# Thirteen matmuls a pair that serve no result, beside the third layer's maxima and the copies after them

### What does this kernel compute?

```
# x: (16, 128, 256), ctx_2048: (16, 128, 256)
x = _L0_xattn_ref(x, ctx_2048, ...)      # 32 query heads, 8 key heads, width 8
x = _L1_xattn_ref(x, ..., ctx_2048, ...) # 16 heads of width 8 over 256 positions
x = _L2_xattn_ref(x, ctx_2048, ...)      # the third layer
x = _L3_xattn_ref(x, ctx_2048, ...)      # a recurrence over the tokens, then a feed-forward part

def _L2_xattn_ref(hidden_states, audio_kv, ...):
    a = _layer_norm(audio_kv, ln_gamma, ln_beta)
    Q = (hidden_states @ Wq.T).reshape(B, Tt, 16, 16).transpose(0, 2, 1, 3)
    K = (a @ Wk.T).reshape(B, Ta, 16, 16).transpose(0, 2, 1, 3)
    V = (a @ Wv.T).reshape(B, Ta, 16, 16).transpose(0, 2, 1, 3)
    scores = jnp.einsum('bhtd,bhsd->bhts', Q, K) * 16 ** -0.5
    attn = jax.nn.softmax(jnp.where(mask, scores, -inf), axis=-1)
    out = jnp.einsum('bhts,bhsd->bhtd', attn, V)
    return hidden_states + jnp.tanh(gate) * (out.reshape(B, Tt, D) @ Wo.T)
```

### What was edited?

A helper issues n bfloat16 matmuls of a 128x128 identity with 512 columns. Two of them are put ahead of each of the four groups of scores, into the bank that the group is about to fill, and five behind the 16 transposes, into bank 6. None of them signals anything, and nothing reads what they write.

```
+            def keep_busy(bank, n):
+                for _ in range(n):
+                    mm(PB[:, bank, :].rearrange("p (a b) -> p a b", b=P), IDB[:, :],
+                       IDB[:, None, :].broadcast_to([P, 4, P]), start=True, stop=True)
...
                     if m >= 2:
                         pe.wait_ge(sem["max_read2"], at(j, "max_read2", m - 1))
+                    keep_busy(bank, 2)
                     for k in range(4):
                         for r in range(2):
                             rows_ = slice(64 * r, 64 * r + K2)
...
                 for c in BOTH:
                     last = turn_packed(4 + c, QN2[:, c, :, :].rearrange("p a b -> p (a b)"))
                 last.then_inc(sem["scores2"], 1)
+                keep_busy(6, 5)
                 yield
```

### What did one profiled run look like?

How to read it: one execution, slowest core, us unless ns; L and a number is a source line. 1 busy time by engine, 2 the same in 40 slices (tenths; PEclk the granted TensorE clock), 3 DMA queues, 4 the chain that set the end, 5 groups by cost and what they waited for, 6 DMA issues and landing times. The chain is left out here.

```text
span 1384.5 us, 20363 instructions
## 1 busy us (share of the span) xinstructions
PE 1050.3 (76%) x8339; PEld 617.2 (45%) x8339; DVE 854.8 (62%) x1552; ACT 687.8 (50%) x996; POOL 222.2 (16%) x316
## 2 busy tenths in 40 slices
PE   3576778788778779787778878787888878777774
PEld 2232445355443545354444545345453545335433
DVE  5453636875487745975487745876478654874253
ACT  1725674456625665346625655356635555344112
POOL 0030004210132003210132002210032001320120
PEclk9976969896879859897889959797698978887676
DMA  6000000000000000000000000000000000000000
GB/s 205 24 10 9 1 20 14 9 1 28 5 17 2 9 20 14 9 1 9 24 11 9 1 28 14 9 0 9 24 10 9 1 9 1 1 1 8 1 0 8
DMA packets 25588, 20.27 MB, mean 15 GB/s; under 512 B 10676, under 2 KB 22420, under 8 KB 25239
## 3 DMA queue, kind: packets, MB, share of 16 engines
q1 hardware_dynamic: 25494, 18.97, 4.6%
HBM read 16.86 MB, written 2.10 MB: 14 GB/s over the span
## 5 line engine op out<-in xcount | busy, mean ns | idle before, releaser
L1298 DVE TENSOR_REDUCE NM<-PB 128x4 f32<-128x1024 f32 (+1 forms) x192 | 224.5, 1217 | 103.5 <-PE PB L501 96.0
L872 ACT ACTIVATE PROB<-PB 128x1024 f32<-128x1024 f32 x192 | 186.5, 1023 | 46.8 <-PE PB L576 42.1
L1222 POOL TENSOR_TENSOR A<-A,RR 128x512 f32<-128x512 f32 x64 | 81.5, 1274 | 256.8 <-DVE A L1634 256.8
L391 PE MATMUL PB<-IDH,QN 128*128 128x128 f16 x768 | 69.5, 253 | 51.4 <-DVE QN L1535 19.0
L567 PE MATMUL PB<-KT,QT 25*128 25x256 f16 x512 | 60.3, 333 | 57.9 <-DVE NM L1298 48.3
L1200 POOL TENSOR_TENSOR RSTD<-VE,NHALF 128x2 f32<-128x2 f32 x16 | 11.2, 698 | 579.4 <-DVE VE L1568 579.4
L1634 DVE TENSOR_TENSOR_SCAN A<-WS,A 128x512 f32<-128x512 f32 x64 | 99.2, 1550 | 2.2
L851 ACT ACTIVATE PB<-M 128x1024 f32<-128x1024 f32 x64 | 64.3, 1021 | 46.4 <-DVE NM L1298 39.5
L391 PEld LDWEIGHTS PB<-IDH,QN 128*128 128x128 f16 x768 | 57.2, 115 | 67.0 <-DVE KN L1370 21.6
L584 PE MATMUL PB<-PROB,V 128*32 128x256 f32 x1024 | 70.8, 395 | 10.3 <-DVE EX L1468 9.9
L797 PE MATMUL PB<-VT,SREP 128*128 128x512 f32 x128 | 73.4, 665 | 4.4 <-DVE A L1631 3.8
(11 more groups left out here) (228 smaller groups left out, 2211.9 us busy)
## 6 DMA issues: line engine op xcount, KB each, us to landing
CXT<-in_turned SPq DMA_DIRECT2D x8, 512.0 KB, 3.6
W<-in_wall SPq DMA_DIRECT2D x1, 2272.0 KB, 9.2
X<-in_x SPq DMA_DIRECT2D x8, 256.0 KB, 2.7
C<-in_ctx_in SPq DMA_DIRECT2D x8, 256.0 KB, 2.7
out_x<-OUT SPq DMA_DIRECT2D x8, 256.0 KB, 2.3
M<-in_mask SPq DMA_DIRECT2D x8, 128.0 KB, 2.1
M0T<-in_mask_t SPq DMA_DIRECT2D x8, 128.0 KB, 2.1
W<-in_wall SPq DMA_DIRECT2D x1, 1024.0 KB, 8.2
```

The source lines that it names most:

```text
L391: last = pe.transpose(h16(bank)[:, P * k:P * k + P], src[:, P * k:P * k + P], IDH[:, :])
L872: act.activation(PROB[:, slot:slot + 2, :], PB[:, bank:bank + 2, :], ACT.Exp).then_inc(sem["exp_done"], 1)
L1222: tt(A3[:, d], A3[:, d], RR[:, :, :, :], ALU.mult).then_inc(sem["pr3"], 1)
L1298: dve.tensor_reduce(dst, PB[:, bank:bank + 2, :].rearrange("p b (h s) -> p b h s", s=width), X_AXIS, ALU.max, negate=True).then_inc(sem["m ...
```

### How long did it take before?

| | before |
|---|---|
| time, median of 3 runs | 1386.97 us (1385.77 to 1389.65) |
| profiled execution | 1386.31 us, span 1384.5 us |
| mean granted clock of PE | 0.826 |
| PE busy | 1050.3 us (76%) |
| PE weight loads | 617.2 us (45%) |
| DVE busy | 854.8 us (62%) |
| ACT busy | 687.8 us (50%) |
| POOL busy | 222.2 us (16%) |

### Faster or slower?

The kernel needs nearly the same time, 0.41% less.

With the change the kernel takes 1383.48 us (median of 9 runs, 1378.43 to 1385.78) against 1388.8 us (9 runs, 1385.77 to 1390.47). The ratio is 0.9959, with a 95% interval of 0.9944 to 0.9974: faster by 0.4%. The profiled execution after took 1382.19 us, its span is 1380.4 us.

The account below looks back on a forecast made before the run. PE at clock 0.50 was taken to set the pace through the third layer's rounds and output projection; 5.2 us gained less 0.5 for fills is 4.7 us a pair, 38 us over eight, so about 1350 us, range 1328 to 1398.

Parts of the forecast that it names:

- The fills hold the clock at 1.00 in most pairs: Third layer's tail: fills add PE activity where the clock is lost and were expected to hold it at 1.00.
- the way to the other side: PE idle about 2 us before the transposes: clock falls anyway, 1.8 us a pair lost, about 1401 us; slower: chance 0.23.
- The gain of a pair, 4.7 us: Third layer's tail, per pair: 5.2 us from faster transposes, rounds, turning back and projection, less 0.5 us for fills.
- A round: Scores, exponential and product: from 1.12 to about 0.75 us each, about 2.6 us gained over seven.
- Turning back and projection: After the rounds: some 5 us of PE work at clock 0.50 would take about 2 us less per pair.
- The transposes, forecast at 0.6 us: The 16 transposes behind the maxima: from 1.89 to 1.25 us, a gain of 0.6 us per pair.
- The fills' own price: A 512-column fill costs at most 0.31 us at full speed, 0.47 us at half; first two delay DVE about 0.3 us.
- Over eight pairs 38 us: Whole kernel: the 4.7 us gain of a pair taken over all eight pairs, giving about 1350 us.
- The likeliest case, 1350 us: Whole kernel: clock held in most pairs, 38 us gained; chance of faster by over 0.3% was 0.68.

### Why was the prediction right about direction and size per pair, and wrong about the time?

The main cause of the small outcome, 0.4% instead of the 2.7% forecast: the 13 fills do not hold PE's clock, they only bring it back, and in the profiled execution it was at 1.00 through the rounds in four pairs of eight. Of the other four, two lost it again within the rounds and two did not get it back before the rounds were over. A pair that had it took 20.7 us from the first maximum to the last result of the third layer (the last pair 19.6 us), one that did not took 25.0 to 25.5 us. With the five fills behind the transposes alone, and the eight ahead of the maxima left out, six pairs in a row had it and the kernel took 1360.75 us, ratio 0.9792 (0.9771 to 0.9812). So, added to the five, the eight fills ahead gave away most of what the five earned.

- **"The fills hold the clock at 1.00 in most pairs": wrong, and the step that failed.** With them the granted clock fell 4.4 to 5.3 us behind the first maximum in seven pairs of eight, in or at the end of the pause of 1.94 us in which PE waits for DVE's last maximum. The prediction named this pause as the way to the other side and then gave it too little weight. It also priced it as all or nothing, with fills that only cost time once the clock is lost. In seven pairs it was lost, and in most of these it was then won back, which neither case had. Filling this pause as well held the clock over the transposes (1.07 us instead of 1.89 us) in every pair, but in the first seven pairs it was lost again after two more waits, of 0.90 and 1.08 us, and the kernel took 1379.69 us.
- **What the fills do instead: start the clock again.** Transposes and the five fills keep PE at work without a pause from 5.3 us behind the first maximum on. In the changed kernel, pairs whose clock had fallen at 4.76 us had it back at 8.2 us, and pairs in which it had fallen at 4.44 us had it back only at 21.5 us. Work between the two was the same. The same 13 matmuls with 16 columns did not bring it back for the rounds in any pair.
- **Why every second pair missed.** The two fills ahead of the first group make DVE wait 0.46 us for its first scores. From the maxima of a pair that got the clock back to those of the next it then is 153.9 us, not the 153.6 us of the kernel with the five alone. The fall of the clock slides from 4.76 to 4.44 us behind the first maximum, and the next pair misses the return and takes 160.1 us; after it the fall is at 4.76 us again. A delay alone is enough: with the five fills behind, and 0.56 us of unused DVE work ahead of the maxima, three of pairs 2 to 7 missed and the ratio was 0.9869 against 0.9792 (1373.76 us, on a chip where the kernel before took 1392.94 us). That is shown for a delay; that it accounts for all of the difference to the changed kernel's 0.9959 is not. Nor do the runs show why a third of a microsecond in the place of the fall decides whether the clock is back for the rounds.
- **The eight fills harm in a second way when the clock has already fallen.** With the two ahead of the first group left out, the clock fell 1.5 to 1.9 us behind the first maximum in pairs 2 to 7, two fills took about 1.0 us, the maxima up to the writing of their two parts took 6.2 to 6.4 us instead of 4.9, and the gain was gone (ratio 0.9994). The theory that only the first two fills do harm fell with that run. Without the five, the eight were no loss against the kernel before (ratio 0.9962, three slow executions of ten left out). The one traced execution of that kernel, a slow one, had its rounds at half speed in all pairs, and why the faster ones were faster is open.
- **The gain of a pair, 4.7 us: right in sum, and partly by luck.** Pairs that got the clock back took 20.7 us where the same stretch took 24.9 to 26.0 us before, 4.2 to 5.3 us less. A round took 0.68 us (scores at 495.80, then at 496.48) where 0.75 was forecast and 1.12 was before, which is 3.1 us over seven rounds, not 2.6. Turning back and projection, by the stretch from the first reciprocal to the last result, gave 0.4 to 1.7 us (5.3 to 6.6 us before, 4.9 us now), not 2. The transposes, forecast at 0.6 us, gave nothing in these pairs, as they still ran at half speed, 1.89 us.
- **The fills' own price: about right.** The price was forecast at no more than 0.31 us for a fill at full speed and 0.47 us at half. Five at half speed took 2.34 us and five at full speed 1.24 us; the first maximum waits 0.46 us, where 0.3 was forecast. The Trainium skill, page "TensorE: Matmul & The Clock Gate", Part 1, gives 426.7 ns from start to start for 512 columns at the lower clock. The trace agrees: two of the five fills of the third pair, issued while the clock was 0.50, started 0.43 us apart, at 492.60 and 493.03 us.
- **"Over eight pairs 38 us": wrong by where it multiplied.** The eight tails lost 19.3 us, not 38, as half of the pairs gave 1 us or less. And 9.8 us came back in the seven stretches between them, which no step of the prediction had. About 0.5 us a pair is seen beside the kernel with the five alone (133.2 against 132.7 us after a pair that got the clock back), which is about the 0.46 us of wait behind the first fills. The clock has a part outside the tails too: the stretches after the second, fourth and sixth pair have 34.1 us at half speed and took 134.9 to 135.0 us, and those with 27.3 us took 132.5 to 133.2 us. There are three of the slower kind in the changed kernel, two before and none with the five alone. The rest was not taken apart further. The first 163.9 us became 167.2 us, although the first fill comes only 1.0 us ahead of that mark; two kernels that have no fill ahead of it had 163.2 and 166.7 us there. So these 3.3 us can't be put down to the fills.

The Trainium skill, page "TensorE: Matmul & The Clock Gate", section "Terms", puts the penalty of the lower clock at the time spent there times one minus the clock's share. By that rule, 76 us less at half speed would be worth 38 us. The trace says otherwise: the span fell by 4.1 us. Nor do two kernels with the same number of matmuls go by it: with 16 columns in each of the 13 fills the traced execution had 2 x (1 - 0.837) x 1377.9 = 449 us at half speed, 43 us more than with 512, and its span was 2.5 us shorter (the records of both clocks begin at about 74 us). The measurement decides: a microsecond at half speed has no fixed price. It costs little where another engine sets the pace: with the five fills alone the clock fell 1.5 to 1.6 us behind the first maximum in the second to the seventh pair, and the maxima up to the writing of their two parts took 5.0 to 5.1 us in place of 4.9.

The predicted direction was right and the range of 1328 to 1398 us holds the measured 1383.48 us, but that speaks for the forecast of the time less than it seems. The likeliest case, 1350 us, is close to a kernel that was not made by this change: the five fills without the eight. And a net gain of this size needs no clock won back for the rounds: the kernel with 16 columns had its rounds at half speed and measured a ratio of 0.9931 in its two faster executions of four.

### What carries over to other kernels?

Fills that bring PE's clock back belong where PE already works without a pause, ahead of a stretch in which PE sets the pace: here five behind the transposes were worth 2.1%, and eight more ahead of a stretch that DVE paces took most of that away again. Look at the granted clock pair by pair, not at its mean, which also depends on where the record of the clock begins (at 32 us in one of these traces, at 74 us in others), and take each group of fills out by itself, since a delay of half a microsecond can decide whether a whole stretch runs at 1.2 or at 2.4 GHz. A net change of half a per cent in such a kernel is no proof of its mechanism.

### What did the runs show of the hardware that was not expected?

- A loop and the clock can fall into step. With the five fills alone pairs 2 to 6 took 153.6 us each, with fills of 16 columns 157.0 us each, and the clock fell and rose at the same place in each of them; with the whole change pairs alternated between 153.9 and 160.1 us. In step, the same gain or loss comes in every pair.
- In the pairs that missed the return, the clock stayed at 0.50 through the rounds up to 21.5 us behind the first maximum, while the profile has PE busy for 4.00 us of 4. A full busy share in the profile doesn't say that the clock is about to rise.
- The stretch up to the first maximum of the first pair was 163.2 to 167.2 us long in one execution of each kernel, though the kernels differ in it at most in its last 3 us. The Trainium skill, page "TensorE: Matmul & The Clock Gate", Part 1, says that the gate's observation of PE runs freely and is not reset by the start of a kernel; the traces agree in that the clock's low stretches in this part differ between executions, as from 84.3 to 91.1 and 94.5 to 125.2 us before, and 83.8 to 124.8 us after.
